# V of the next batch in six banks of the taps, and positions and masks in rows of their own, in the turn between attention and deformable convolution

### Which function is being tuned?

```python
x = x + _L0_conv_ref(_gn(x), ...)          # attention: 8 heads of 48, 1024 tokens, then a projection
x = x + _L1_conv_ref(_gn(x), ...)          # deformable 3x3 convolution, batch norm, gelu
# x is (8, 384, 32, 32) fp32; in _L1_conv_ref:
offset = jnp.clip(_conv(x, off_w, off_b), -max_off, max_off)     # 18 channels, max_off = 8
mask = 2.0 * jax.nn.sigmoid(_conv(x, mask_w, mask_b))            # 9 channels
y = _deform_conv(x, offset, mask, proj_w, proj_b)
# _deform_conv samples x bilinearly at (row + ky - 1 + dy, column + kx - 1 + dx) for each of the 9 taps,
# scales by the mask, and multiplies by proj_w (384 x 384 per tap)
```

### Which lines change?

The turn's order is rewritten. V tiles leave the two G banks and go to the R6 banks that the taps use later (2, 0, 1, 3, 4, 5, 3, 4), with counters of their own; three tiles stand in the turn, two among the first hats, three in unit 0. Offsets fill 18 rows and masks 9 rows of their own (POSS rows 0, 32, 64, 96), so two operations that merged them on VectorE are gone, and ScalarE now writes the masks' high half. The near/far decision goes ahead of unit 0's hats on VectorE; the rows of the image's second half are split in unit 1 instead of in the turn; GpSimd splits unit 1's hats before the first sampling matrices; ScalarE's copy of Q for the next image's first pair of heads (`heads_alone`) goes ahead of the group norm.

```diff
...
-POS_FILL = [("v", n) for n in range(6)]
-HX_FILL = [("v", 6), ("v", 7)]
+V_BANKS = (2, 0, 1, 3, 4, 5, 3, 4)
+V_PRODUCTS = 3 * CT
...
-    fill = POS_FILL if start else [None] * len(POS_FILL)
-    out += [fill[0], ("comb",), fill[1], fill[2], ("pos", 0), ("mask", 0), fill[3], ("reach",), fill[4], ("pos", 1),
-            fill[5], ("mask", 1)]
-    return with_readers([n for n in out if n])
+    out += [("comb",), ("pos", 0), ("reach",), ("mask", 0), ("pos", 1), ("mask", 1)]
+    return with_readers(out)
...
-        CLIP, MSK = M32[0:BOTH, 0:HALF], M32[0:BOTH, HALF:2 * HALF]
+        CLIP, MSK = [XP[:, :, :, :, :].rearrange("p a t h w -> p (a t h w)")[0:BOTH, 2 * n * HALF:2 * (n + 1) * HALF]
+                     .bitcast(fp32) for n in range(2)]
...
+                    hat_halves(1, split_0, mask_1)
                     for c in range(ring(reach)):
                         split_m(0, c)
-                    hat_halves(1, split_0, mask_1)
...
                 read_chunk(("oT", CT - 1, 1), sec, b)
+                if not final:
+                    heads_alone(sec, 0, b + 1)
...
-                if not final:
-                    heads_alone(sec, 0, b + 1)
...
-                    read_chunk(POS_FILL[0], sec, b + 1)
                 act.wait_ge(dve_read, sec.at(("comb",), "D"))
                 act.activation(MSK, chunk(sec, ("comb",))[0:BOTH, :], ACT.Tanh, bias=CBIAS[0:BOTH, 1:2],
                                scale=0.5).then_inc(act_read, 1)
+                act.wait_ge(act_read, sec.at(("comb",), "A"))
+
+                def mask_high(h):
+
+                    r = h * HEAD_B + LO_ROW
+                    act.activation(POSS[MASK_ROW:MASK_ROW + TAPS, cols_of(h)], MSK[r:r + TAPS, :],
+                                   ACT.Copy).then_inc(mask_high_done, 1)
+
+                def v_halves(n):
+
+                    act.wait_ge(v_full, b * QT + n + 1)
+                    act.activation(VS[:, n, :, HD:2 * HD],
+                                   R6[:, V_BANKS[n], 0:CH].rearrange("p (h d) -> p h d", d=HD),
+                                   ACT.Copy, scale=W_UN).then_inc(v_high, 1)
+
+                mask_high(0)
 
                 def hats(ps, u, read_count):
 
                     act.wait_ge(act_read, read_count)
                     act.activation(v, v, ACT.Relu, bias=1.0, scale=-1.0).then_inc(hat_ready, 1)
 
-                for u in range(2):
-                    if not final:
-                        for name in (POS_FILL[1:3], POS_FILL[3:5])[u]:
-                            read_chunk(name, sec, b + 1)
-                    name = ("pos", u)
-                    hats(chunk(sec, name), u, sec.at(name, "A"))
+                hats(chunk(sec, ("pos", 0)), 0, sec.at(("pos", 0), "A"))
                 if not final:
-                    read_chunk(POS_FILL[5], sec, b + 1)
+                    v_halves(0)
+                    v_halves(1)
+                mask_high(1)
+                hats(chunk(sec, ("pos", 1)), 1, sec.at(("pos", 1), "A"))
+                if not final:
+                    v_halves(2)
...
+                        v_halves(3)
+                        v_halves(4)
...
+                            if not final and u == 0 and c == 1:
+                                v_halves(5)
...
+                            if not final and u == 0 and n in (1, 3):
+                                v_halves(6 + n // 2)
...
-                link(dve.tensor_scalar(CLIP, CLIP, float(MAX_OFF), IS_POS[0:BOTH, :], ALU.min, ALU.mult))
-                if not final:
-                    read_chunk(POS_FILL[1], sec, b + 1)
-                dve.wait_ge(act_read, sec.at(("comb",), "A"))
-                link(dve.scalar_tensor_tensor(CLIP, MSK, IS_MASK[0:BOTH, :], CLIP, ALU.mult, ALU.add))
+
                 def position_halves(h):
 
-                    half, cols = CLIP[h * HEAD_B:h * HEAD_B + OFF_CH, :], cols_of(h)
-                    link(dve.tensor_copy(POSS[0:OFF_CH, cols], half))
-                    dve.tensor_tensor(POSS[LO_ROW:LO_ROW + OFF_CH, cols], half, POSS[0:OFF_CH, cols],
-                                      ALU.subtract).then_inc(pos_ready, 1)
+                    r, cols = h * HEAD_B, cols_of(h)
+                    dve.tensor_scalar(POSS[0:POS_CH, cols], CLIP[r:r + POS_CH, :], float(MAX_OFF), 0.0,
+                                      ALU.min, ALU.add).then_inc(pos_high, 1)
+                    dve.wait_ge(pos_high, b * 2 + h + 1)
+                    dve.scalar_tensor_tensor(POSS[LO_ROW:LO_ROW + POS_CH, cols], CLIP[r:r + POS_CH, :], float(MAX_OFF),
+                                             POSS[0:POS_CH, cols], ALU.min, ALU.subtract).then_inc(pos_ready, 1)
+
+                def mask_low(h):
+
+                    r, cols = h * HEAD_B + LO_ROW, cols_of(h)
+                    dve.wait_ge(mask_high_done, b * 2 + h + 1)
+                    dve.tensor_tensor(POSS[MASK_LO_ROW:MASK_LO_ROW + TAPS, cols], MSK[r:r + TAPS, :],
+                                      POSS[MASK_ROW:MASK_ROW + TAPS, cols], ALU.subtract).then_inc(mask_ready, 1)
 
                 def mask_hats(ps, u, hat_count):
 
                     dve.wait_ge(hat_ready, hat_count)
                     dve.tensor_tensor(v, ps[:, :], v, ALU.mult).then_inc(dve_read, 1)
 
+                def v_lower(n):
+
+                    dve.wait_ge(v_high, b * QT + n + 1)
+                    dve.scalar_tensor_tensor(VS[:, n, :, 0:HD], R6[:, V_BANKS[n], 0:CH].rearrange("p (h d) -> p h d", d=HD),
+                                             W_UN, VS[:, n, :, HD:2 * HD], ALU.mult, ALU.subtract).then_inc(v_low, 1)
+
                 position_halves(0)
-                if not final:
-                    read_chunk(POS_FILL[2], sec, b + 1)
-                dve.tensor_reduce(RMX[0:BOTH, :], CLIP, AX.X, ALU.max,
+                dve.tensor_reduce(RMX[0:HEAD_B + POS_CH, :], CLIP[0:HEAD_B + POS_CH, :], AX.X, ALU.max,
                                   apply_absolute_value=True).then_inc(rows_max, 1)
-                position_halves(1)
+                mask_low(0)
+                both = chunk(sec, ("reach",))[0:1, 0:128].rearrange("p (h c) -> p h c", c=HEAD_B)[:, :, 0:POS_CH]
+                dve.tensor_reduce(FMX[:, 0:1], both, AX.XY, ALU.max).then_inc(dve_read, 1)
+                dve.wait_ge(dve_read, sec.at(("reach",), "D"))
+                dve.tensor_scalar(FAR[:, 0:1], FMX[:, 0:1], NEAR_OFF - 2.0 ** -6, 0.0,
+                                  ALU.is_gt, ALU.add).then_inc(reach_known, 1)
                 name = ("mask", 0)
                 mask_hats(chunk(sec, name), 0, b * PER_HATS + 1)
                 dve.wait_ge(dve_read, sec.at(name, "D"))
                 link(dve.tensor_tensor(H16, TV[:, cols_of(0)], IS_LO.to_broadcast([128, HALF]), ALU.mult))
                 dve.tensor_tensor(HL[:, 0, :], TV[:, cols_of(0)], H16, ALU.subtract).then_inc(first_hats, 1)
                 if not final:
-                    read_chunk(POS_FILL[3], sec, b + 1)
-                dve.reduce_max(FMX[:, 0:1], chunk(sec, ("reach",))[0:1, 0:128], AX.X).then_inc(dve_read, 1)
-                dve.wait_ge(dve_read, sec.at(("reach",), "D"))
-                dve.tensor_scalar(FAR[:, 0:1], FMX[:, 0:1], NEAR_OFF - 2.0 ** -6, 0.0,
-                                  ALU.is_gt, ALU.add).then_inc(reach_known, 1)
-                if not final:
-                    for name in POS_FILL[4:6]:
-                        read_chunk(name, sec, b + 1)
+                    v_lower(0)
                 dve.wait_ge(reach_known, b + 1)
                 mask_hats(chunk(sec, ("mask", 1)), 1, b * PER_HATS + 2)
+                if not final:
+                    v_lower(1)
+                    v_lower(2)
...
+                def halves_of_second():
+
+                    position_halves(1)
+                    mask_low(1)
...
+                        v_lower(3)
+                        v_lower(4)
...
+                        if u == 1:
+                            halves_of_second()
...
-                    fill_chunk(POS_FILL[0], sec, b + 1)
+                v_free = {0: (xt_low, b * 2 * CT + 4), 1: (xt_low, b * 2 * CT + 2 * CT), 4: (conv_read, b * 2 + 1),
+                          5: (conv_read, b * 2 + 2), 6: (v_low, b * QT + 4), 7: (v_low, b * QT + 5)}
+
+                def next_v(n, first=0, end=V_PRODUCTS):
+
+                    if first == 0 and n in v_free:
+                        pe.wait_ge(*v_free[n])
+                    for m in range(first, end):
+                        t, (xp_, wp_) = m // 3, ((0, 0), (0, 1), (1, 0))[m % 3]
+                        w = WVO + wp_ * TAPW + t * CH
+                        last = pe.matmul(R6[:, V_BANKS[n], 0:CH], XA[:, t, xp_, n * 128:(n + 1) * 128], WALL[:, w:w + CH],
+                                         start=(m == 0), stop=(m == V_PRODUCTS - 1))
+                    if end == V_PRODUCTS:
+                        last.then_inc(v_full, 1)
...
+                    pe.wait_ge(mask_high_done, b * 2 + half + 1)
+                    rows = slice(0, MASK_ROW + TAPS)
```

(110 more changed lines are left out.)

5 lines of the change are left out of this document (removed).

### Where does the old version spend its time?

How to read it: one execution, slowest core, us unless ns; L and a number is a source line. 1 busy time by engine, 2 the same in 40 slices (tenths; PEclk the granted TensorE clock), 3 DMA queues, 4 the chain that set the end, 5 groups by cost and what they waited for, 6 DMA issues and landing times.

```text
span 3641.7 us, 88959 instructions
## 1 busy us (share of the span) xinstructions
PE 3294.1 (90%) x33434; PEld 1908.4 (52%) x33434; DVE 2295.2 (63%) x3770; ACT 1666.2 (46%) x2684; POOL 1277.1 (35%) x1183
## 2 busy tenths in 40 slices
PE   5898999989999899989999899998999989997991
PEld 3254555555555555545556455554555545554660
DVE  5965676756766576755757567675676656765333
ACT  4264444544454443644437344464344544463443
POOL 0161333523343232622327133361334423352440
PEclk9799999999999999999999999999999999998996
DMA  4000001000010000100010000100001000001007
GB/s 135 18 3 36 1 1 38 26 12 1 2 38 37 1 2 2 38 36 1 2 38 3 36 2 1 38 2 36 1 2 38 37 1 2 2 21 70 1 2 312
DMA packets 12151, 97.80 MB, mean 27 GB/s; under 512 B 2777, under 2 KB 2905, under 8 KB 4972
## 3 DMA queue, kind: packets, MB, share of 16 engines
q1 hardware_dynamic: 9468, 67.41, 4.8%
q0 software_dynamic: 1152, 12.58, 0.8%
q10 hardware_dynamic: 1008, 11.01, 0.8%
HBM read 56.26 MB, written 34.60 MB: 25 GB/s over the span
## 4 chain that ended last, share of the span: by engine, by line
PE 53%; issue 21%; POOL 15%; DVE 6%; ACT 3%; DMA 1%; DVEq 0%; POOLq 0%; SPq 0%; ACTq 0%
PE R L1533 20%; POOL PL L619 14%; PE R L1514 12%; PE G L1276 6%; PE G L1309 5%; PE G L1502 2%; PE R L1426 2%; DVE MXP L1016 2%; PE R L1351 1%; DVE M L1205 1%; ACT PL L855 1%; PE G L1494 1%; PE G L1453 1%; PE G L1448 1%; PE R L1412 1%
## 5 line engine op out<-in xcount | busy, mean ns | idle before, releaser
L1533 PE MATMUL R<-P,WALL 128*128 128x512 f16 x3888 | 980.7, 379 | 0.3 <-issue 0.3
L619 POOL TENSOR_TENSOR PL<-P 128x1024 f16<-128x1024 f32 x256 | 573.2, 2243 | 571.8 <-ACT P L778 569.7
L1016 DVE TENSOR_REDUCE MXP<-G 128x1 f32<-128x512 f32 x926 | 629.8, 687 | 163.6 <-PE G L1309 159.3
L1514 PE MATMUL R<-MHL,XB 128*128 128x240 f16 (+14 forms) x7776 | 723.6, 235 | 2.6 <-DVE P L1226 2.5
L656 POOL TENSOR_TENSOR MHL<-M,MHL 128x280 f16<-128x280 f32 (+2 forms) x576 | 364.6, 635 | 855.7 <-ACT MHL L865 854.3
L778 ACT ACTIVATE P<-R 128x1024 f32<-128x1024 f32 x512 | 520.8, 1023 | 242.1 <-PE R L1351 235.0
L1514 PEld LDWEIGHTS R<-MHL,XB 128*128 128x128 f16 x7776 | 571.9, 98 | 105.6 <-DVE P L1226 2.8
L1533 PEld LDWEIGHTS R<-P,WALL 128*128 128x128 f16 x3888 | 378.6, 98 | 395.0 <-issue 0.5
L1066 DVE TENSOR_TENSOR PL<-P 128x1024 f16<-128x1024 f32 x256 | 453.2, 1770 | 180.0 <-ACT P L778 179.8
L1351 PE MATMUL R<-QK 48*128 48x512 f16 (+1 forms) x3072 | 438.9, 395 | 53.3 <-issue 31.6
L1205 DVE TENSOR_TENSOR M<-G,PL 128x240 f32<-128x240 f32 (+17 forms) x864 | 251.3, 319 | 279.7 <-ACT PL L855 162.9
(11 more groups left out here) (142 smaller groups left out, 3530.7 us busy)
## 6 DMA issues: line engine op xcount, KB each, us to landing
XA<-x SPq DMA_DIRECT2D x8, 1536.0 KB, 9.5
X<-x SPq DMA_DIRECT2D x8, 1536.0 KB, 6.5
x_scratch<-X SPq DMA_DIRECT2D x7, 1536.0 KB, 5.1
y_scratch<-XP ACTq DMA_DIRECT2D x7, 1536.0 KB, 7.2
WALL<-y_scratch SPq DMA_DIRECT2D x6, 1536.0 KB, 14.8
out<-WALL POOLq DMA_DIRECT2D x6, 1536.0 KB, 10.8
QK<-x_scratch SPq DMA_DIRECT2D x4, 1536.0 KB, 16.9
P<-wd SPq DMA_DIRECT2D x9, 576.0 KB, 5.0
```

What stands on the lines that cost most here:

```text
L619: pool.tensor_tensor(PL[:, s % P_BUFS, :], P32[:, s % P_BUFS, :], high_view(s), ALU.subtract).then_inc(p_low_pool, 1)
L1016: dve.reduce_max(MXP[:, name[1] % 2, n // 2, n % 2:n % 2 + 1], chunk(sec, name)[:, :], AX.X).then_inc(dve_read, 1)
L1514: last = pe.matmul(out, XT[:, x_part, g * BOX_Y + r, t * 128:(t + 1) * 128], MHL[:, m_part, o + at:o + at + (hi - lo) * (x1 - x0)], start= ...
L1533: last = pe.matmul(R6[:, CT + ct, :], WALL[:, w:w + 128], PHL[:, u % 2, part // 2, t, :], start=(u % TAPS == 0 and n < CT), stop=(u % TAPS ...
```

### How fast was the old version?

| | |
|---|---|
| time, median of 3 runs | 3647.55 us (3641.84 to 3650.81) |
| the profiled execution's own time | 3643.52 us |
| its span | 3641.7 us |
| TensorE products (PE) busy | 3294.1 us, 90% |
| VectorE (DVE) busy | 2295.2 us, 63% |
| ScalarE (ACT) busy | 1666.2 us, 46% |
| GpSimd (POOL) busy | 1277.1 us, 35% |
| mean granted TensorE clock | 0.964 |

### Did it help?

Run time went down by 2.3%.

The changed kernel takes 3560.98 us (median of four; before, on the same chip, 3645.92 us): a ratio of 0.9765, 95% interval 0.9749 to 0.978, or 85 us less. The spans of the two profiled executions differ by 3641.7 - 3560.7 = 81.0 us.

The account below looks back on a forecast made before the run. It took TensorE's idle time in turn and unit 0, 10.7 us a batch, as the bound: net 7 us in seven turns, 49 us, plus 3 us in the last, gives 52 us less, 3596 us, range 3574 to 3622.

Parts of the forecast that it names:

- the bound: Turn and unit 0 behind it: TensorE idles 8.23 + 2.50 = 10.7 us of 39.5 us, seven times; the gain stays below this.
- net 7 us: Each of seven turns with unit 0 and 1: some 10 us less in the turn, 3 us given back.
- the turn gets some 10 us shorter: Last offset convolution to first sampling product: 26.24 us would come near the bare chain, about 15 to 17 us.
- the bare chain of the last batch: Last batch's turn, which has no next V: the chain through TensorE, VectorE and ScalarE alone takes 14.2 us.
- Unit 0 and 1 give back 3 us: Unit 0 takes three V tiles, about 4.7 us, partly hidden by 2.5 us idle; unit 1 about 1.8 us of VectorE work.
- The last batch, 3 us in the prediction: Last turn: gains the links and the wait, 4 us, less 1 us of new order: 3 us.
- the wait of 2.36 us for unit 1's hats: Last batch: TensorE waited 2.36 us; putting unit 1's hats ahead of GpSimd's split was to gain this.
- The two VectorE links, 0.48 and 0.74 us: On the way to the positions in the turn: two VectorE operations of 0.48 and 0.74 us are taken off.
- The case for slower: Turn bound by branch and hats gains only 5 us, unit 0 and 1 pay 6.5: 3658 us; chance of slower 0.04.

### Why was the prediction right in direction and too small?

The forecast was 3596 us, 52 us faster, with a range down to 3574; the measured time is 3560.98 us, 85 us faster. Direction and place were right: the turn, from the last offset convolution to the first sampling product, and unit 0 behind it hold the whole gain. The prediction took too little from them.

- **The main cause.** V's way through two shared PSUM banks and GpSimd's order together held back 58 of the 85 us: with V in six banks of its own and GpSimd doing unit 1's hats first, and nothing else changed, the kernel took 3589.01 us. The other 27 us come from the rest of the change. With its short position chain and all V ahead of the first sampling product the kernel gained 56 us, no more than without the chain; with three V tiles in unit 0 and the long chain only 22 us. So neither gives the 27 us alone. How much of them is the shorter chain and how much V's new places between its links was not separated.
- **The step that failed is the bound.** The prediction let a batch gain only from TensorE's idle time in the two stretches, 10.7 us, and took TensorE's busy time there as fixed: net 7 us. On the mean of seven batches the idle time fell by 7.4 us (10.7 to 3.3), but the busy time fell too, by 4.1 us (29.3 to 25.2), for the same 171 products: 11.5 us in all. The 4.1 us, 29 us in seven batches, were put at nothing. In the second batch the busy time went from 18.01 + 10.73 to 12.66 + 13.46 us. Part of it goes with the granted clock: before, unit 0 was busy 9.7 to 9.8 us in the four batches at 1.00 and 10.7 us in the three at 0.90 to 0.92. The rest was not separated.
- **By its terms, "the turn gets some 10 us shorter" was low by 2.3 us.** It went from 26.8 to 14.5 us on the mean of seven, 16 us more in seven turns. That it ended near the bare chain of the last batch, 14.2 us, is luck: the changed kernel's last batch, without V, went through its turn in 11.4 us, so the other turns end 3 us behind the new bare chain.
- **"Unit 0 and 1 give back 3 us" was high by 1.2 us.** The prediction counted 4.7 us of V in unit 0, less some of 2.5 us idle, and 1.8 us of VectorE's rows in unit 1; with all the idle time used these leave 4.0 us, not 3. Measured, unit 0 grew by 0.8 us (13.2 to 14.0): its idle time fell from 3.0 to 0.5 us, and 27 more products added 3.3 us of busy time, not 4.7. The rows cost nothing in unit 1 but a wait of 0.87 us at the start of unit 2; from unit 1 to the next turn the batches lost 1.0 us each. That is 1.8 us in all, and 9 us less in seven batches than forecast.
- **The last batch, 3 us in the prediction, gained 6.7 us** (27.6 to 20.9 in the two stretches). The prediction took the wait of 2.36 us for unit 1's hats at its length, and in the last batch alone. With GpSimd's old order put back into the changed kernel the last batch lost 3.7 us, and each other batch 3.3 us for a wait of 2.07 us: sampling products behind the wait took up to 1.7 times as long (18 in 2.10 us instead of 1.22). Here a wait cost its length and the slower products behind it.
- **The two VectorE links, 0.48 and 0.74 us, were read rightly.** In the last batch the positions' wait fell by 1.3 us (3.58 to 2.27). What they are worth alone was not tried. Putting the second half's rows or the late decision back cost less than the intervals can tell (ratios 0.9774 and 0.9771 against 0.9765).
- **The case for slower did not come.** It had the turn gain 5 us and unit 0 and 1 pay 6.5; the turn gained 12.3 us, and 1.8 us were paid. It was near to something, though: with V moved and the chain left long, the kernel was some 35 us slower than with V left in the turn (3623.87 and 3589.01 us on two chips, 22 and 58 us faster than the kernel before on the same ones).

Whether moved V wins or loses is read in the two stretches. In the long chain V fills TensorE's waits: with three tiles moved to unit 0 the turn went from 20.8 to 23.0 us, its granted clock from 1.00 to 0.71, and one V tile of nine products from 1.63 to 3.09 us. In the changed kernel taking the same three tiles out shortened the turn from 19.4 to 14.5 us. That the lower clock makes the whole of the loss in the first case was not isolated; a run with filler products in place of V was not made. The copy of Q ahead of the group norm was not tried by itself either.

The Trainium skill, page "TensorE: Matmul & The Clock Gate", Part 1 on the clock gate, says that the default state is throttled and that activity releases the throttle, between 1.2 and 2.4 GHz. The trace agrees: in the long chain with V moved out, behind waits of 1.70, 1.45 and 1.28 us, nine V products took 3.09 us instead of 1.63. The Trainium skill, page "Perfetto Trace Analysis", section on optimization strategy, says that a gap which repeats on the engine that should be saturated can mean too little PSUM for the next tile. The trace of before agrees: 20 waits for V's reads, 22.4 us in all, which are gone with six banks.

### What carries over to other kernels?

When a prologue's waits are taken out one by one, price them together: here banks alone gave 32 us, GpSimd's order alone 7, both 58, because the first laid bare the wait that the second takes away. Work that fills waits belongs in a stretch while the stretch's own chain is longer than it: moving three V tiles out gained 29 us with the short chain and lost 36 us with the long one and no V between its links. Look at each engine's first instruction behind the point where a chain ends: an order that had cost TensorE nothing in some batches and at most 1.6 us in others became a wait of 2.07 us in every one when the other waits went. And do not take busy time as fixed: here it fell by 4.1 us a batch for the same products.

### What did the runs show of the hardware that was not expected?

TensorE's granted clock fell to 0.71 on the mean of a 23.1 us turn whose listed waits were at most 1.70 us each, and stayed at 1.00 in a turn of 20.9 us with waits of up to 1.70 us and more V between them. In the changed kernel TensorE waits the same 1.95 us for unit 0's hats in all seven turns, yet three of them took 15.4 us at a granted clock of 0.89 and four 13.8 us at 1.00.
